# Filler matmuls in the front of a fused block, and a later load of the folded weights

## The edit

`keep_warm` is a matmul of 512 columns whose result nobody reads. One is added after the fourth block's `h0` columns, one after the third block's logits, and one after the second block's row turns. Four are added before the slot table and one after it. The wait for the fourth block of rows moves from the end of the front to before the four. SyncE waits for the second tile's gather before it issues the load of the folded weights, and everything behind it in its order; VectorE's wait for them moves from ahead of the first tile to ahead of the loop that starts at the seventh.

```diff
@@ SyncE
                 sp.dma_start(h0_rows[512 * blk:512 * blk + 512, :].rearrange("(t p) d -> p t d", p=P),
                              h0r[:, BLK * blk:BLK * blk + BLK, :]).then_inc(s_h0st, 16)
+            sp.wait_ge(s_xg[1], 16)
             sp.dma_start(w12in[:, 0], w1_d).then_inc(s_fold, 16)
             sp.dma_start(w12in[:, 1], w2_d).then_inc(s_fold, 16)
@@ TensorE
             h0_columns(3)
+            keep_warm(1, bank[5], zeros)
             logits(2)
+            keep_warm(1, bank[5], zeros)
             logits(3)
             pe.wait_ge(s_const, 16)
             mm(bank[4][:, 480:480 + E], ident, K("iota")[:, 0:E], start=True, stop=True).then_inc(s_iota, 1)
             for blk in range(NB):
                 h0_of_tiles(blk)
+                if blk == 1:
+                    keep_warm(1, bank[5], zeros)
@@
                 if n == 5:
+                    pe.wait_ge(s_h0r, NB)
+                    keep_warm(4, bank[7], const)
                     slot_table()
+                    keep_warm(1, bank[7], const)
@@
-            pe.wait_ge(s_h0r, NB)
             keep_warm(1, bank[7], const)
             pe.wait_ge(s_exp0, 32)
@@ VectorE
-            dve.wait_ge(s_fold, 64)
             dve.wait_ge(s_hpad, 1)
             xgT_copy(0, 0, False)
             for j in range(4):
@@
                 hidden(j, j % 2, True)
                 y_copy(j - 2, j - 2, None)
+            dve.wait_ge(s_fold, 64)
             with dve.Fori(1, ROUNDS - 1) as jj:
```

## The computation

```python
# layer 0, tokens T = 2048, features 128, 8 experts, top 2
masked_w = weight * mask[None]
w_bot = einsum('bg,got->bot', cond_8, masked_w)
h0 = einsum('bnt,bot->bno', x, w_bot) + bias
logits = h0 @ gate_w
top_v, top_i = top_k(logits, 2)
expert_out = sum of the two experts: (silu(h0 @ Wg[e]) * (h0 @ Wu[e])) @ Wd[e], weighted by softmax(top_v)
shared = silu(h0 @ Sg) * (h0 @ Su) @ Sd
x = x + expert_out + shared
# layer 1: x = x + ffn(cond(x)); ffn = attention, layer norm, top-1 routed
# layer with w1, b1, w2, b2 (no nonlinearity between them), layer norm
```

## Baseline

| what | value |
|---|---|
| median of 3 timed runs | 403.95 us (398.64 to 405.22) |
| profiled execution, its own time | 389.9 us |
| profiled execution, its span | 387.7 us |
| mean granted TensorE clock | 0.961 |
| TensorE matmul, weight load | 336.3 us (87%), 266.9 us (69%) |
| VectorE, ScalarE, GpSimd | 254.5, 196.7, 190.1 us |
| DMA moved | 38.37 MB, mean 99 GB/s |
| chain that ended last | TensorE 59%, VectorE 17%, issue 6%, ScalarE 5% |

### Its profile

The page is one execution under the profiler, slowest core; times in us unless marked ns, Lnnn a source line. Parts: engine busy times, 40 slices in busy tenths (PEclk is TensorE's granted clock), DMA queues, the critical chain, the costliest instruction groups (busy, mean ns, idle before and its releaser), DMA issues.

```text
span 387.7 us, 8514 instructions
## 1 busy us (share of the span) xinstructions
PE 336.3 (87%) x2677; PEld 266.9 (69%) x2683; DVE 254.5 (66%) x647; ACT 196.7 (51%) x415; POOL 190.1 (49%) x233
## 2 busy tenths in 40 slices
PE   7989989999999999399998999999999788977900
PEld 2655667778877887399898899899767676622300
DVE  1569576656665653277777777786477866288794
ACT  1765333334433472167767767777485430556520
POOL 0618784334443107506686687636092410268852
PEclk9999999999999999879999999999999989999865
DMA  6999516122212211143542553550900000000001
GB/s 212 338 397 400 218 30 219 56 63 58 58 56 56 54 37 43 54 143 93 167 155 90 165 154 95 154 157 23 89 2 3 4 3 0 2 0 26 16 14 54
DMA packets 24884, 38.37 MB, mean 99 GB/s; under 512 B 4163, under 2 KB 17827, under 8 KB 24211
## 3 DMA queue, kind: packets, MB, share of 16 engines
q1 hardware_dynamic: 22035, 33.01, 27.7%
q0 software_dynamic: 2272, 4.66, 4.5%
q10 hardware_dynamic: 544, 0.26, 0.2%
HBM read 32.21 MB, written 5.70 MB: 98 GB/s over the span
## 4 chain that ended last, share of the span: by engine, by line
PE 59%; DVE 17%; issue 6%; ACT 5%; another core or an unknown queue 4%; POOL 3%; DMA 2%; SPq 1%; DVEq 0%; ACTq 0%
PE bank L1020 6%; PE bank L1003 6%; PE bank L1004 6%; PE bank L1081 6%; PE bank L1083 5%; PE bank L1082 5%; PE bank L1012 3%; PE bank L1102 3%; PE bank L1099 2%; PE bank L1101 2%; DMA vecs<-in_vecs 2%; PE bank L1150 2%; PE bank L1206 1%; PE bank L1268 1%
## 5 line engine op out<-in xcount | busy, mean ns | idle before, releaser
L1081 PE MATMUL bank<-x1T_hi,w_hi 128*128 128x256 f32 x192 | 56.3, 293 | 11.0 <-DVE x1T_lo L1559 6.5
L495 POOL DMA_INDIRECT xg<-h_rows,slot_tok x39 | 37.2, 954 | 45.5 <-PE bank L993 41.8
L1082 PE MATMUL bank<-x1T_lo,w_hi 128*128 128x256 f32 x192 | 54.9, 286 | 0.0
L1083 PE MATMUL bank<-x1T_hi,w_lo 128*128 128x256 f32 x192 | 54.8, 286 | 0.0
L1571 DVE TENSOR_TENSOR hb_lo<-bank,hb_hi 128x512 fp32r<-128x512 f32 x48 | 33.2, 691 | 25.0 <-ACT hb_hi L723 22.1
L512 POOL DMA_INDIRECT yg<-y_rows,pos_u x32 | 35.3, 1104 | 25.1 <-DMA y_rows<-ysb 16.5
L1081 PEld LDWEIGHTS bank<-x1T_hi,w_hi 128*128 128x128 f32 x192 | 37.4, 195 | 12.4 <-DVE bank L1589 4.7
L655 ACT ACTIVATE prod<-bank 128x352 f32<-128x352 f32 x39 | 18.1, 464 | 54.5 <-PE bank L1004 54.5
L723 ACT ACTIVATE hb_hi<-bank 128x512 fp32r<-128x512 f32 x48 | 28.7, 598 | 24.8 <-DVE bank L1589 12.8
L1082 PEld LDWEIGHTS bank<-x1T_lo,w_hi 128*128 128x128 f32 x192 | 37.5, 195 | 0.0
L1083 PEld LDWEIGHTS bank<-x1T_hi,w_lo 128*128 128x128 f32 x192 | 37.4, 195 | 0.0
(11 more groups left out here) (266 smaller groups left out, 799.5 us busy)
## 6 DMA issues: line engine op xcount, KB each, us to landing
wk<-in_wexp SPq DMA_DIRECT2D x16, 512.0 KB, 3.4
w12in<-in_w SPq DMA_DIRECT2D x2, 2048.0 KB
wk<-in_wexp SPq DMA_DIRECT2D x16, 256.0 KB
wgu<-in_wgu SPq DMA_DIRECT2D x1, 2816.0 KB, 15.8
y_rows<-ysb SPq DMA_DIRECT2D x39, 64.0 KB
wd<-in_wd SPq DMA_DIRECT2D x1, 1536.0 KB, 14.2
xT<-in_xT SPq DMA_DIRECT2D x1, 1024.0 KB, 6.4
h_rows<-h0r SPq DMA_DIRECT2D x4, 256.0 KB, 7.2
```

The lines of the kernel that those rows point to most:

```text
L495: nc.gpsimd.indirect_dma_start(out=xg[:, j % 4, :], out_offset=None, in_=h0_rows, in_offset=bass.IndirectOffsetOnAxis(ap=slot_tok[:, j:j + ...
L1081: mm(o, w_hi[k][:, a:a + P], x1T_hi[:, par], start=True, stop=False)
L1082: mm(o, w_hi[k][:, a:a + P], x1T_lo[:, par], start=False, stop=False)
L1083: last = mm(o, w_lo[k][:, a:a + P], x1T_hi[:, par], start=False, stop=True)
```

## Forecast, written ahead of the run

TensorE, busy 9.2 us in ten, paces the front until the first tile is turned, and the rest follows. Fillers make that tile about 5 us late, the later load 0 to 1 us; 5 us slower in sum. Forecast 406 us, range 395 to 412.

## Measured

New time over old: 1.0122, so slower.

In 42 timed runs each, the changed kernel takes 396.77 us in the median (393.94 to 403.04), the kernel before 397.62 us (388.02 to 405.43). The ratio is 1.0122, 95% interval 1.0084 to 1.0160: the change is 1.2% slower, 4.8 us, within the 2% that counts as the same. The ratio compares only the executions within 1.5% of the fastest of their own kernel, which are 38 of the 42 with the change but 7 of the 42 before it, so it is not the quotient of the two medians, which is 0.998. The profiled executions have spans of 387.7 us before and 391.2 us after.

A forecast was written before the change was run, and what follows sets the result against it.

The forecast's parts named there:

- The one in the row turns: Filler in the row turns: moves TensorE by 0.9 us, mostly into waits for vector work that the logits fillers delay.
- The filler behind it: Filler after the slot table: adds 0.9 us ahead of the shared products, which follow in order.
- the stated sum: First tile about 5 us late, nothing later takes it back; in all 5 us slower at an unchanged clock.
- the first term: Two fillers ahead of the third and fourth logits delay these, and vector work waiting for them, by about 1.8 us.
- the table's: Four fillers before the slot table, begun near 40.4, end near 43.9 us; the table starts about 4.6 us late.
- The later load: Fold weights moved off the time before the first gathers: little gain; sharing DMA with gathers and expert loads, 0 to 1 us.
- The strongest way to the other side: Front at half clock in most timed runs, fillers prevent it: 394 us; no own chance, faster by over 2% got 0.17.
- the 14 us of that case: What the fillers win by preventing half clock in the front, before their 5 us cost is taken off.

## Afterwards

### Why the prediction was right about the loss, and not about its base

**The bound.** The prediction said that TensorE paces the front and that the fillers there delay the first tile of tokens, and that nothing later takes this back. In the traces with the front at full clock it holds: the first tile came 4.75 us late, and the product `w1` by `w2` behind all tiles 5.14 us.

**Main cause.** By the ratio the kernel is 1.2% slower (1.0122, interval 1.0084 to 1.0160, 4.8 us), because seven of the eight fillers stand on the path to the first tile. They take 0.86 us each, 6.0 us together, and 4.75 of these reach the first tile; the rest fills time in which TensorE had waited. With all eight fillers and the load left where it was, it took 40.90 us from the first `h0` columns to the first tile instead of 35.97, and the ratio was 1.0114 (1.0012 to 1.0217). With the later load alone the ratio was 0.9985 (0.9917 to 1.0053). The unchanged kernel against itself gave 1.0081 (1.0029 to 1.0133), so it is the positions in the traces that show this loss, more than the ratio. Over all executions the loss is not seen: the medians are 397.62 us before and 396.77 us after, as the changed kernel's granted clock is higher in the mean (below).

**The terms of the sum.** Two fillers among the logits were put at 1.8 us and measured 1.4; with only these two and the one in the row turns added, the way to the first tile grew by 1.34 us. The one in the row turns moved nothing behind it, as said. The slot table was to start 4.6 us late and started 3.9 late, since the four fillers began at 39.72 us and not near 40.4. The filler behind it cost the 0.9 us that were said. The 4.6 and the 0.9 us add up to 5.5, but the prediction wrote "about 5"; 4.75 were measured. So the first term was mis-sized by some 0.4 us and the table's by 0.7, and that the stated sum lies so close owes something to its rounding down.

**The later load.** It was said to bring little and to cost 0 to 1 us. The first tile's product followed its turn after 0.84 us both before the change and after it: VectorE had not waited for those weights. Moved beside the gathers, the load fills the DMA engines (share 0.85 to 1.05 from 50 to 70 us) and TensorE loses 0.4 us among the tiles by the two profiled traces, 0.8 us against the kernel with all fillers and the load where it was. Without fillers the later load cost nothing there (94.6 us from the first tile to the product, against 95.0).

**The clock.** The strongest way to the other side was that timed runs, unlike the profiled one, fall to half clock in the gaps of the front, and that fillers give that back. Half clock in the front was found: two further traces of the unchanged kernel had a granted clock of 0.84 from 38 to 60 us, and one of them 0.77 from 16 to 38; their first tiles were turned 4.5 and 8.4 us late. Not all of this is the clock of that stretch. Of the 4.5 us, 2.1 were lost ahead of any added filler, and of the 8.4 us, 2.5 in VectorE instructions that took longer for a reason not found. Three traces with all eight fillers stood at 1.00 throughout the front, but so did two of the four of the unchanged kernel. The firmer sign is the mean clock, 0.942 in 46 executions before and 0.957 in 44 with the change. That about pays for the fillers, as the two medians show, and it came far short of the 14 us of that case, so the time was not 394 us. That the fillers raise the clock is likely, but how is not shown: with three of them alone it was 0.945, with the other five alone 0.948 (4 executions; in the traced one it still fell to half at 17 us and at 52), with the later load alone 0.943.

Ahead of the fall at 17 to 18 us in one of these traces TensorE had been idle 1.21 us and then ran `h0` columns and logits of 8 columns each; ahead of the one at 42 us in the other, 0.76 us of idle time and the table's matmuls of 39 columns. Nearly the same came ahead of the table in the profiled execution before (0.78 us idle), and there the clock stayed at 1.00, so these figures don't tell when it falls. The Trainium skill, "TensorE: Matmul & The Clock Gate", section "Part 1: The HAM clock gate", says that the throttled state is the default and that activity releases it, and that how long one and the same kernel runs throttled at its start differs from run to run. The traces of the unchanged kernel differ too, and in the middle of the front: it stood at 1.00 in two of them and partly at half in the other two.

**The time itself.** 406 us was forecast and 396.77 measured. The step that was off is the base: 406 fits only a time before near the median of the three runs known then, 403.95 us, and 42 runs put it at 397.62. The 5 us added to 403.95 would be 409; the prediction does not say how it came down to 406. The range, 395 to 412, held the time only near its lower end, towards the 394 us of the case in which the fillers give clock back.

### What to carry to other kernels

- A filler is free only as far as it fits into idle time. Before the table there was 0.78 us of it; four fillers of 0.86 us outlasted the one-hots by 2.5 us. Look up what the engine waits for next, and stop the fillers before that.
- A profile whose clock reads 1.00 in the front shows what fillers cost there and hides what they may return. Take the granted clock of many executions, compare at an equal clock for the cost, and compare the mean clocks for the gain.
- Where a kernel's own times spread over 17 us, compare it with itself first. Here that gave a ratio of 1.0081, two thirds of the effect that was to be explained, while the medians of the same executions differed by 0.6% the other way. Look at the medians over all executions as well, and for a cost of a few us at positions in traces.

### What the runs showed of the hardware

- The same program's front ran at a granted clock of 1.00 in two traces, and at 0.92 and 0.81 from 16 to 60 us in two others. The first tile was turned at 48.0 and 48.3 us in the former, at 52.5 and 56.4 us in the latter.
- In the last of them three VectorE instructions ahead of the table took 1.22, 1.28 and 5.73 us instead of 0.17, 0.17 and 4.50, with nothing in the kernel changed; the cause is open.
- A fall can be followed by another: in that trace, at a mean clock of 0.929, the late logits helped to make the one-hots late, TensorE idled 4.02 us ahead of the table, the clock stood at half again from 45 to 52 us, and the shared products took 5.07 us instead of 3.62.
- Three traces (one of the unchanged kernel, one with the later load alone, one with the three front fillers alone) had the product of the conditioned weights, ahead of the first `h0` columns, at half clock, 5.3 to 5.4 us instead of 3.67, where no part of the change stands.
- Loads that kept the DMA engines full (share 0.85 to 1.05) from 50 to 70 us, beside the gathers into four buffers, cost TensorE 1 us at most: 95.4 and 95.5 us from the first tile to the product `w1` by `w2`, against 94.6 to 95.0 in the unchanged kernel.
